# Router scores as eight columns of the value and output-projection products

**Trace summary.** One profiled execution on the slowest core, in us unless ns is written; L12 is line 12 of the kernel. 1 busy time (PEld: TensorE's weight loads), 2 busy tenths in 40 slices (PEclk: granted clock), 3 DMA queues, 4 the chain that ended last, 5 costly groups with the idle time before them and its releaser, 6 DMA issues. The chain is left out here.

```text
span 1551.3 us, 46537 instructions
## 1 busy us (share of the span) xinstructions
PE 1403.7 (90%) x12744; PEld 1168.4 (75%) x12745; DVE 917.5 (59%) x3087; ACT 1099.2 (71%) x2993; POOL 970.2 (63%) x1020
## 2 busy tenths in 40 slices
PE   6999898898988989899898946999999999999997
PEld 4666666666666666666666635999999999999997
DVE  4677776777767777677676723444444444444443
ACT  2777868778687786877768634777777777777774
POOL 2266656566565665666666454777777767776776
PEclk9999999999999999999999956999999999999999
DMA  2711111111111111111111112444444544444443
GB/s 91 232 43 53 43 55 48 41 53 43 51 51 41 53 43 48 54 42 55 41 44 44 31 36 65 63 62 62 62 62 62 67 69 63 62 63 60 64 62 40
DMA packets 124757, 90.08 MB, mean 58 GB/s; under 512 B 17328, under 2 KB 111664, under 8 KB 124464
## 3 DMA queue, kind: packets, MB, share of 16 engines
q0 software_dynamic: 47360, 35.16, 16.4%
q1 hardware_dynamic: 76496, 53.29, 12.0%
q10 hardware_dynamic: 864, 1.19, 0.2%
HBM read 41.81 MB, written 47.78 MB: 58 GB/s over the span
## 5 line engine op out<-in xcount | busy, mean ns | idle before, releaser
L460 POOL DMA_INDIRECT out<-rope_q,token x272 | 420.3, 1545 | 173.0 <-issue 128.6
L609 ACT ACTIVATE hid<-w13e,attention_pack 128x768 f32 x272 | 254.4, 935 | 147.5 <-issue 135.8
L442 POOL DMA_INDIRECT sorted<-rows,slot x256 | 248.1, 969 | 170.0 <-DVE rows L857 99.5
L945 DVE TENSOR_TENSOR probsT<-pb,probsT 128x384 f32<-128x384 f32 x272 | 151.7, 558 | 286.1 <-ACT probsT L624 282.5
L1197 PE MATMUL pb<-tokT,hid 128*128 128x128 f32 x1632 | 231.4, 278 | 1.3 <-ACT tokT L616 1.2
L1202 PE MATMUL pb<-tokT,hid 128*128 128x128 f32 x1632 | 227.3, 276 | 0.0
L1197 PEld LDWEIGHTS pb<-tokT,hid 128*128 128x128 f32 x1632 | 205.1, 193 | 6.4 <-issue 2.3
L1202 PEld LDWEIGHTS pb<-tokT,hid 128*128 128x128 f32 x1632 | 204.9, 193 | 0.0
L524 ACT ACTIVATE probs<-pb,neg_max 128x128 f32<-128x128 f32 x512 | 182.4, 404 | 0.8 <-DVE neg_max L790 0.4
L1060 PE MATMUL pa<-gnn_pack,hid 128*128 128x128 f32 x1024 | 127.7, 285 | 35.2 <-ACT hid L505 35.2
L1060 PEld LDWEIGHTS pa<-gnn_pack,hid 128*128 128x128 f32 x1024 | 121.6, 198 | 41.3 <-ACT hid L505 41.3
(11 more groups left out here) (195 smaller groups left out, 2849.4 us busy)
## 6 DMA issues: line engine op xcount, KB each, us to landing
probs<-sorted SPq DMA_DIRECT2D x272, 66.0 KB, 2.0
xs<-in_x SPq DMA_DIRECT2D x32, 256.0 KB, 2.6
adj_in<-in_adj SPq DMA_DIRECT2D x32, 256.0 KB
out<-xs SPq DMA_DIRECT2D x32, 256.0 KB, 2.3
out<-rope_q,token POOLq DMA_INDIRECT x272, 3.3
sorted<-rows,slot POOLq DMA_INDIRECT x256, 2.3
w13e<-in_w13e SPq DMA_DIRECT2D x1, 3072.0 KB, 13.9
out<-zero_rows SPq DMA_DIRECT2D x1, 2048.0 KB, 22.7
```

The source lines that it names most:

```text
L442: pool.indirect_dma_start(t["sorted"][:], bass.IndirectOffsetOnAxis(ap=slot[:, n, k:k + 1], axis=0), rows[:, n, :], None).then_inc(scatter ...
L460: pool.indirect_dma_start(t["out"][:], bass.IndirectOffsetOnAxis(ap=token[:, u:u + 1], axis=0), expert_out[:, u, :], None, compute_op=ALU. ...
L609: act.activation(w13[:, u % 2, :], w13e[:, bass.ds(expert, 1), :].rearrange("p e n -> p (e n)"), ACT.Copy, scale=norm2[:, 0:1]).then_inc(S ...
L945: dve.tensor_tensor(hhT[:, u % 2, :], pb[2 + u % 2][:, 0:HID_WIDE], act_g[:, u % 2, :], ALU.mult).then_inc(S("hh_done"), 1)
```

**Starting point.**

| | before |
|---|---|
| median of three runs | 1552.9 us |
| the profiled execution: time, span | 1553.15 us, 1551.3 us |
| granted TensorE clock, mean (100 to 880 us: 0.99) | 0.976 |
| TensorE busy, share of the span | 90% |
| ScalarE | 71% |
| GpSimd | 63% |
| VectorE | 59% |
| TensorE busy from 100 to 880 us, of 780 us | 701.71 us |
| the same of ScalarE, VectorE, GpSimd | 592.23, 563.51, 480.82 us |

**Task.**

```python
x = x + _L0_gnn_ref(_layernorm(x), adj, ...)       # 128 batches, 128 tokens, 128 wide
x_in = _layernorm(x)
h = _rmsnorm(x_in, ln1_w)
q, k, v = h @ wq.T, h @ wk.T, h @ wv.T             # 4 heads, 2 of keys and values, 32 wide; then rope
att = softmax(causal(q @ k.T / sqrt(32)))
x2 = x_in + (att @ v) @ wo.T
flat = _rmsnorm(x2, ln2_w)
probs = softmax(flat @ router_w.T)                 # 8 experts
tp, ti = top_k(probs, 2); tp = tp / (sum(tp) + 1e-9)
out = sum over the two experts of tp * ((silu(flat @ w1.T) * (flat @ w3.T)) @ w2.T)
x = x + x2 + out
```

**Modification.** The router's weights (already times the second norm's weights) are put beside the value weights, as eight more columns, and their product with the projection's weights beside the projection's. The first gives the router's part of `hn`, which is multiplied by `ratio2` on GpSimd as `ln2` is; the second gives the router's part of the attention's output. Their sum is `x2 @ wr`, the scores without the root factor of the second norm. Experts are chosen and ranked from these, one turn earlier; the factor is multiplied into the differences on GpSimd before the exponentials. The transposes of the flat rows, the router's product and their copies are gone. The spread of the graph layer's root goes through another bank, and the projection's last batch into bank `pa[2]`.

```diff
+VALUES = KV_HEADS * HEAD_DIM + EXPERTS
+OUTS = DIM + EXPERTS
...
-                  ("wv", (KV_HEADS * HEAD_DIM,)), ("wo", (DIM,)), ("wr", (EXPERTS,)), ("cos", (128,)),
+                  ("wv_wr", (VALUES,)), ("wo_more", (OUTS,)), ("woT", (DIM,)), ("cos", (128,)),
...
-        v = sb("v", [128, PER_GROUP, KV_HEADS, HEAD_DIM])
+        v = sb("v", [128, PER_GROUP, VALUES])
...
+            def ln_logits_out(b):
+                pool.wait_ge(S("v_done"), b + 1)
+                pool.wait_ge(S("logits_done"), b)
+                pool.wait_ge(S("ratio2_done"), b + 1)
+                pool.tensor_tensor(ln_logits[:], v[:, :, VALUES - EXPERTS:VALUES],
+                                   ratio2[:].unsqueeze(2).to_broadcast([128, PER_GROUP, EXPERTS]), ALU.mult
+                                   ).then_inc(S("ln_logits_done"), 1)
...
+                pool.wait_ge(S("rrms2_done"), c + 1)
+                pool.wait_ge(S("under_max_done"), c + 1)
+                pool.wait_ge(S("numer_done"), c)
+                pool.tensor_tensor(exponents[:], under_max[:],
+                                   rrms2[:].unsqueeze(2).to_broadcast([128, PER_GROUP, EXPERTS]), ALU.mult
+                                   ).then_inc(S("exponents_done"), 1)
...
             pipelined(pool, [("D", tokens_step), ("D", sums_out), ("A", rrms_1), ("Z", rstd_1),
-                             ("B", ratio_2), ("Z", add_epsilon), ("D", scatter), ("A", rstd_2),
+                             ("B", ratio_2), ("Z", add_epsilon), ("B", ln_logits_out), ("D", scatter), ("A", rstd_2),
...
             def rrms_out(a):
                 act.wait_ge(S("rrms_psum"), a + 1)
                 act.wait_ge(S("scaled_done"), 4 * a)
-                act.copy(rrms_cols[:], pa[2][:]).then_inc(S("rrms_cols_done"), 1)
+                act.copy(rrms_cols[:], pb[0][:]).then_inc(S("rrms_cols_done"), 1)
...
             def v_out(b):
                 act.wait_ge(S("v_psum"), b + 1)
                 act.wait_ge(S("y_psum"), b)
-                act.copy(v[:], pb[0][:, 0:256].rearrange("p (b g d) -> p b g d", b=4, g=2)).then_inc(S("v_done"), 1)
+                act.wait_ge(S("ln_logits_done"), b)
+                act.copy(v[:], pb[0][:, 0:PER_GROUP * VALUES].rearrange("p (b d) -> p b d", b=4)).then_inc(S("v_done"), 1)
...
-            def flT_out(d):
-                act.wait_ge(S("flT_psum"), d + 1)
-                act.wait_ge(S("router_psum"), d)
-                act.copy(flT[:], pb[3][:]).then_inc(S("flT_done"), 1)
-
-            def logits_out(d):
-                act.wait_ge(S("router_psum"), d + 1)
-                act.wait_ge(S("order_done"), 4 * d)
-                act.copy(logits[:], pa[2][:, 0:32].rearrange("p (b e) -> p b e", b=4)).then_inc(S("logits_done"), 1)
-
             def numerators(d):
-                act.wait_ge(S("under_max_done"), d + 1)
+                act.wait_ge(S("exponents_done"), d + 1)
                 act.wait_ge(S("gates_done"), d)
-                act.activation(numer8[:], under_max[:], ACT.Exp).then_inc(S("numer_done"), 1)
+                act.activation(numer8[:], exponents[:], ACT.Exp).then_inc(S("numer_done"), 1)
...
             pipelined(act, [("C", exps_1), ("A", agg_out), ("C", exps_2), ("C", probsT_out), ("C", rsum_widen), ("B", hnT_out),
-                            ("D", flat_out), ("C", rsumT_out), ("D", flT_out), ("D", logits_out),
-                            ("D", numerators), ("B", v_out), ("A", rrms_out), ("Z", norm_1), ("C", x2_squares), ("B", ln2_out),
+                            ("D", numerators), ("D", flat_out), ("C", rsumT_out), ("B", v_out), ("A", rrms_out), ("Z", norm_1), ("C", x2_squares), ("B", ln2_out),
                             ("A", silus)], once={1: other_weights})
...
+                dve.wait_ge(S("wo_wr_psum"), 1)
+                dve.tensor_copy(wo_more[:, DIM:OUTS], pb[0][:, 0:EXPERTS]).then_inc(S("wo_wr_done"), 1)
...
-                dve.tensor_tensor(x2[:].rearrange("p b c -> p (b c)"), pa[1][:], ln2[:].rearrange("p b c -> p (b c)"),
-                                  ALU.add).then_inc(S("x2_done"), 1)
+                first = pa[1][:, 0:3 * OUTS].rearrange("p (b d) -> p b d", b=3)
+                dve.tensor_tensor(x2[:, 0:3, :], first[:, :, 0:DIM], ln2[:, 0:3, :], ALU.add)
+                dve.tensor_tensor(x2[:, 3, :], pa[2][:, 0:DIM], ln2[:, 3, :], ALU.add
+                                  ).then_inc(S("x2_done"), 1)
+                dve.wait_ge(S("ln_logits_done"), c + 1)
+                dve.tensor_tensor(logits[:, 0:3, :], first[:, :, DIM:OUTS], ln_logits[:, 0:3, :], ALU.add)
+                dve.tensor_tensor(logits[:, 3, :], pa[2][:, DIM:OUTS], ln_logits[:, 3, :], ALU.add
+                                  ).then_inc(S("logits_done"), 1)
...
             def choose(d):
 
                 dve.wait_ge(S("logits_done"), d + 1)
-                dve.wait_ge(S("gates_done"), d)
-
+                dve.wait_ge(S("ranked_done"), d)
                 dve.sem_inc(S("logits_seen"), 1)
                 for n in range(PER_GROUP):
                     last = dve.max(sorted8[:, n, :], logits[:, n, :])
                 last.then_inc(S("sorted_done"), 1)
                 dve.wait_ge(S("sorted_done"), d + 1)
-                dve.wait_ge(S("numer_done"), d)
+                dve.wait_ge(S("exponents_done"), d)
...
-            def slots(d):
+            def ranked(d):
 
                 dve.wait_ge(S("rank_psum"), d + 1)
                 dve.tensor_tensor(rank[:], pb[0][:, 0:64].rearrange("p (b l) -> p b l", b=4),
                                   list_end[:].unsqueeze(1).to_broadcast([128, PER_GROUP, LISTS]), ALU.add
                                   ).then_inc(S("slot_steps"), 1)
-                dve.wait_ge(S("slot_steps"), 3 * d + 1)
+                dve.wait_ge(S("slot_steps"), 2 * d + 1)
                 dve.tensor_tensor(rank[:], rank[:], chosen[:].rearrange("p b k e -> p b (k e)"), ALU.mult)
-                dve.tensor_tensor(list_end[:], list_end[:], pb[0][:, 64:80], ALU.add).then_inc(S("slot_steps"), 1)
-                dve.wait_ge(S("slot_steps"), 3 * d + 2)
+                dve.tensor_tensor(list_end[:], list_end[:], pb[0][:, 64:80], ALU.add
+                                  ).then_inc(S("slot_steps"), 1)
+                dve.wait_ge(S("slot_steps"), 2 * d + 2)
+                dve.wait_ge(S("slot_done"), d)
                 dve.tensor_reduce(slot_f[:].rearrange("p b k -> p (b k)"),
                                   rank[:].rearrange("p b (k e) -> p (b k) e", k=CHOICES), X_AXIS, ALU.add
-                                  ).then_inc(S("slot_steps"), 1)
-                dve.wait_ge(S("slot_steps"), 3 * d + 3)
+                                  ).then_inc(S("ranked_done"), 1)
+
+            def slots(d):
+
+                dve.wait_ge(S("ranked_done"), d + 1)
                 dve.wait_ge(S("rows_free"), d)
                 dve.tensor_copy(slot[:], slot_f[:]).then_inc(S("slot_done"), 1)
 
             pipelined(dve, [("C", probsT_out_1), ("B", norm_2), ("C", probsT_out_2), ("A", gram_product),
-                            ("Z", stats_1), ("A", ms_out), ("C", yT_out), ("B", ropes_k), ("D", choose),
-                            ("B", ropes_q), ("C", x2_out), ("D", slots), ("D", gates), ("A", scale_hid_1),
-                            ("B", maxes_1), ("A", scale_hid_2), ("B", maxes_2), ("A", x1_out)],
+                            ("Z", stats_1), ("D", slots), ("A", ms_out), ("C", yT_out), ("B", ropes_k), ("D", gates),
+                            ("B", ropes_q), ("C", x2_out), ("A", scale_hid_1), ("C", choose),
+                            ("B", maxes_1), ("A", scale_hid_2), ("B", maxes_2), ("C", ranked), ("A", x1_out)],
                       once={0: gram_weights, 1: routing_tables})
...
+                pe.wait_ge(S("rrms_cols_done"), 1)
+                pe.matmul(pb[0][:, 0:EXPERTS], woT, wr, start=True, stop=True).then_inc(S("wo_wr_psum"), 1)
+
+            def aggregate(a, c):
                 pe.wait_ge(S("ln1_done"), a + 1)
                 pe.wait_ge(S("adj_ready"), a + 1)
-                pe.wait_ge(S("rrms_cols_done"), a)
+                pe.wait_ge(S("ms_done"), a)
+                if c is not None:
+
+                    pe.wait_ge(S("logits_done"), c)
                 for n in range(PER_GROUP):
                     last = pe.matmul(pa[2][:, cols(n)], ln1[:, n, :], adj_eps[:, n, :], start=True, stop=True)
                 last.then_inc(S("agg_psum"), 1)
 
-            def project(c):
+            def project(c, a):
                 pe.wait_ge(S("yT_done"), c + 1)
-                for n in range(PER_GROUP):
-                    last = pe.matmul(pa[1][:, cols(n)], yT[:, cols(n)], wo[:], start=True, stop=True)
+                if a is not None:
+
+                    pe.wait_ge(S("ms_done"), a + 1)
+                for n in range(PER_GROUP):
+                    out = pa[1][:, OUTS * n:OUTS * (n + 1)] if n < 3 else pa[2][:, 0:OUTS]
```

(100 more changed lines are left out.)

**Predicted.** No engine alone bounds a turn: TensorE to the roots' spread, ScalarE to the last silu, then TensorE. 0.5 us a turn, 16 us in 31 turns, plus 3 us in the drain: 1534 us, range 1515 to 1549.

**After the run.** Faster: a run takes 4.1% less time than it did.

The changed kernel takes 1489.88 us, the median of four runs (1486.98 to 1491.35), against 1553.58 us in the four runs of the kernel before: 0.9586 of its time, 95% interval 0.9568 to 0.9603, or 64 us less.

What follows compares the result with a forecast made beforehand.

Steps and rivals of the forecast that it cites:

- two blocks of TensorE's work: TensorE's solid stretch before the spread loses the flat rows' turn, 0.47 us, and the router, 0.89 us, a turn.
- most of it is lost to a new wait: Second hidden product waits for logits behind GpSimd's product; the 1.5 us sooner spread gives only 0.5 us a turn.
- GpSimd's queue: Root, ratio and adjacency's addition, ahead of the logits' product: starts from the unmoved mean square, ends at 508.18 us.
- The ranks: About 0.35 us moved from before the spread to behind the scores, taking back the scores' gain of 0.1 to 0.3 us.
- The drain: After the regular turns, the shorter chain of the last group gives 3 us more.
- The columns: Eight more columns in the products cost some 0.1 us a turn.
- The way to a slower kernel: GpSimd's queue or choosing 1 us later, ranks and second hidden products slip 0.5 us a turn: about 1568 us; slower 0.09.

**Why the prediction was wrong.**

The forecast was 1534 us, faster by 19 us; the kernel took 1489.88 us, faster by 64 us. The direction was right, the size was not, and the time lies far outside the range of 1515 to 1549 us.

**The main cause of the measured gain: two blocks of TensorE's work in a stretch where TensorE alone sets the pace.** From the transposes of `hn` to the spread of the graph layer's roots TensorE runs on but for one gap of 0.25 us, and ScalarE's long stretch begins only behind the spread. This part fell from 9.38 to 7.71 us, the turn from 27.52 to 25.97 us. With the transposes of the flat rows and the router's product put back alone, as work nobody reads, the part took 8.99 us, the turn 27.09 us, and the kernel 1519.01 us instead of 1489.88: 29 of the 64 us. The prediction named this stretch and priced it nearly right: 1.5 us against a measured 1.67. It counted 31 turns, and 28 shrank in full.

**The step that failed: "most of it is lost to a new wait".** The prediction let the second hidden product wait for the router scores of this turn, behind GpSimd's root, ratio and adjacency, and so cut 1.5 us a turn to 0.5; 1.55 us were measured. Such a wait isn't in the kernel. The sum of the scores is taken for group c, two behind, and its GpSimd product was made one turn earlier, when that group was one behind. The trace of the changed kernel shows VectorE adding the scores at 506.80 us and GpSimd starting its product at 507.20 us. GpSimd's queue itself was forecast to within 0.01 us; only nobody waits for it. The wait for the scores that does exist, behind the projection and VectorE's own list, is 0.32 us.

**What such a wait would have cost.** With TensorE's second hidden product made to wait for this turn's GpSimd product, the turn grew by 0.47 us and the time to 1503.23 us, 13 us more. The prediction gave up 1 us a turn, but its wait was longer: it also had two sums on VectorE behind the GpSimd product, and counted from the transposes of `hn` it started the hidden product another 0.42 us later than that run did. No run put them there. If those 0.42 us passed on in full, the loss would be about 0.9 us a turn, an estimate. So the price is not shown to be wrong; what was wrong is that the wait exists.

**The ranks.** Moving them from ahead of the spread to behind the scores takes 0.36 us from one place and puts it into the other, and the prediction expected them to use up what the scores gained. What was measured: the part from the spread to the output product grew by only 0.13 us (9.48 to 9.61). Before the change ScalarE set this part and TensorE had slack in it; the ranks used the slack up. A second set of products of their size behind the scores cost its full 0.36 us a turn and brought 1499.54 us; the same set ahead of the spread cost 0.23 us a turn and brought 1495.84 us. With the two blocks gone, the move has thus gained about 0.23 us a turn, and nothing more fits behind the scores. With the two blocks still there, it gained 0.43 us (27.52 against 27.09).

**The drain was undersized: 3 us forecast, 16.35 us measured.** The drain is the stretch from the last output product to the first expert tile; it fell from 75.55 to 59.20 us. At its end little else overlaps the routing. Each of the last two groups had to let the rows before it land, and only then normalized, transposed, multiplied, chose and ranked. Scores taken without the root factor don't need the flat rows at all: the transposes and the router's product are gone, and choosing and ranking now happen during the scatter. For the last group it took 9.44 us from the landing to the lists' ends before and 2.12 us after. With choosing and ranking alone put back behind the landing, the kernel took 1494.18 us, 4.3 us more, and its drain was 5.5 us longer. The forecast counted one shorter chain of 3 us, and two were in a row, each about 7 us shorter. Two smaller parts of this weren't forecast either. TensorE's clock was at its lower level there, which made the transposes and the router's product take 1.12 and 1.87 us, against 0.63 and 1.04 us in a regular turn. And the last group's root on GpSimd no longer stands ahead of the last scatter but one, which now begins 0.81 us behind its gates instead of 1.90 us; in its new place it holds up the last group's step behind the landing by 0.56 us.

**It was not VectorE's order.** Before the change VectorE ranked and computed gates ahead of scaling the hidden chunks, and no longer does. In the kernel before, with the gates moved behind the first scaling, this scaling came 0.78 us sooner and the time was 1554.71 us against 1553.91 in the same comparison: no gain. In the trace ScalarE is busy without a break from its copy of the spread roots to the silus, and so came last.

**The columns.** Eight more columns were priced at 0.1 us for both products. The values' products took 0.84 us to the next product with 64 columns and 0.85 with 72, the projection's 0.94 with 128 and 0.97 with 136: 0.04 us together.

**The way to a slower kernel didn't occur.** It needed GpSimd's queue or the choosing of experts to come 1 us later, and so the choosing to end behind the scores. `chosen` was ready at 510.33 us and the scores ended, as TensorE's next instruction shows, at 511.02 us.

**The sum.** The spans differ by 66 us, 47 more than the forecast 19. Of these 47 the regular turns are 27.4 (28 x 1.55 = 43.4 us against 16), and that is where the assumed wait stood. The drain is 13.4 (16.35 us against 3), three turns with a slower clock before the change are 4.9, the start is 1.2 and the second stage 0.3.

**What to carry to other kernels.**

In software-pipelined code, write down for each wait the group number of both sides before putting a price on it: a wait for group c on something that another stage did when c was one stage younger is a wait for the last turn, and cost nothing here. Split a turn into parts by which engine is solid in each, and price a removal only in the part where its engine is the solid one; after a gain, the next few tenths belong to another engine, as the 0.36 us behind the scores show. Count the drain separately, once for each group that runs through it alone, and with the clock that the trace shows there: a chain that hides in every regular turn shows in the drain.

**What the runs showed of the hardware.**

A product of few columns isn't a cheap one here. The router's four products of 8 columns held TensorE for 503.99 - 503.10 = 0.89 us, the values' of 64 columns for 0.84 us, and eight more columns cost 0.01 us. Each has 128 columns of its stationary operand to load, and the profile lists two products and two loads for each product of the program (x8 for four). The weight loads of one turn's router, in the timeline of the kernel before, take as long as the products:

```profile
503.07 0.97 PEld L1152 LDWEIGHTS pa<-attention_pack,flT 128*128 128x128 f32 x8 [0.64 <-ACT flT L579]
```

The Trainium skill, "TensorE: Matmul & The Clock Gate", section "LDWEIGHTS (loading the stationary operand)", says that a load's time goes by the columns of the stationary operand. The trace fits this as far as it goes: at 128 stationary columns throughout, four products of 8, 64, 72 and 128 moving columns took 0.89, 0.84, 0.85 and 0.94 us. No run here changed the stationary columns.

Three output products of the profiled execution before ran at the lower clock for a while, in the turns that begin at 266, 488 and 737 us: 5.47 us instead of 3.84, so 1.63 us each and 4.9 us in all, in this one execution. The stretch from 266 to 272 us of the kernel before, and the same part of a turn of the changed one (columns: stretch, length, busy us and count of TensorE, weight loads, VectorE, ScalarE and GpSimd, granted clock, share and GB/s of transfers):

```profile
266.00:272.00 6.00, 5.53 (x34) 5.53 (x35) 1.08 (x4) 5.97 (x26) 3.21 (x4) 0.72 0.13 45
```

```profile
488.00:494.00 6.00, 5.31 (x46) 5.12 (x47) 3.86 (x13) 5.91 (x25) 3.08 (x4) 1.00 0.13 45
```

A granted clock of 0.72 is a mean of the two levels, 1.2 GHz for part of the stretch and 2.4 GHz for the rest; ahead of it, from 262 to 266 us, TensorE was busy for 2.68 of 4 us, with a wait of about 1.1 us for the silus at its end. The run of the kernel before with its gates later has such products too, at 322, 517 and 656 us. In the changed kernel, where that wait is 0.47 us, and with the two blocks put back, where it is 0.89 us, the regular turns have none. In "TensorE: Matmul & The Clock Gate", section "What's actually happening", the Trainium skill has the clock follow TensorE's recent activity. The shorter wait fits that, but no run changed the wait alone, and the other turns of the kernel before have the same wait at the full clock, so whether it is the cause stays open. In the regular turns this part of the gain is 4.9 of the 66 us.

The first output product begins at 27.91 us before and at 26.74 us in the changed kernel. In the five kernels made from the changed one it begins between 27.50 and 27.89 us, though they do nearly the same work up to there. So most of the 1.2 us of the start lies within what differs between executions, and none of it is shown to come from the change.
